# Stacked attention operands of two layers: each read back from DRAM in one DMA, with the repeats made by the writes

## The chip, the cores and the metric

The kernel runs on the 8 cores of one Trainium2 chip. Each core holds one batch element (512 tokens of width 128) and all weights, and the cores don't talk to each other. The metric is the device time in microseconds of the slowest core.

## The reference

Two transformer layers with adaptive layer norm, in float32, for x of shape (8, 512, 128). Cut to what matters:

```
# layer 0
h = layernorm(x) * (1 + ca) + sa
xn = layernorm(h) * ln_g + ln_b
q, k, v = xn @ Wq + bq, xn @ Wk + bk, xn @ Wv + bv        # 16 heads of 8
pos = relative_shift(einsum('bihd,jhd->bhij', q + v_bias, pe @ Wp))
attn = softmax((einsum(q + u_bias, k) + pos) * 8 ** -0.5)
x = x + ga * ((attn @ v) @ Wo + bo)
x = x + gb * moe(layernorm(x) * (1 + cb) + sb)            # 2 shared experts, 8 experts, top 2
# layer 1
h = layernorm(x) * (1 + ca) + sa
q, k = h @ Wq.T * 8 ** -0.5, h @ Wk.T                     # 16 half-heads of 8, causal
w = softmax(causal(q k)) ; w = w[:, :, 0] - lam * w[:, :, 1]
x = x + ga * (rmsnorm(w @ v) * (1 - LAMBDA_INIT)) @ Wo.T
x = x + gb * (expert 0 of the second mixture, then a layer norm)
```

The scores q k are sums over 8 products only, and they need float32 accuracy.

## The kernel before, in words

TensorE multiplies bf16 here, so a float32 `q` and `k` are each split into three bf16 parts: part 1 is the rounded value, part 2 the rounded rest, part 3 the rounded rest of that. Six of the nine products of parts matter. A head has 8 dimensions, so six products fill 48 rows of the contraction: `qs[0:48, head, token]` and `ks[0:48, head, token]` are stacks whose rows pair the right parts, and one matmul of them gives a head's scores. Rows 64 to 67 carry the negated row maxima. `wps`, the weight of the positions, is stacked in the same way.

The parts come out of `part_q` and `part_k` with one partition for each (dimension, head). The stack wants one partition for each (product, dimension) and the heads side by side. The kernel turns one into the other through scratch tensors in DRAM. `send_parts` writes six parts from SP's queue (L269), in the order q1, k1, q2, k2, q3, k3, each when ScalarE (L411) has rounded it; between them VectorE forms the rests (L404). `load_stacks` waits until the three parts of q are written, then reads the q stack of the first four heads, then the k stack of these, then q and k of the other twelve (L262). `load_stack` does each with three DMAs: 24 rows (part 1 of q three times, or parts 1, 2, 3 of k), 16 rows, 8 rows.

The order of the rest around it. SP's queue is strictly in order: the loads of the inputs, three writes of `wp_part` (L292), the three reads of `wps`, the writes and reads of q and k, then the weights of the experts into a ring of four buffers (L308).

First layer: `front_t` ends with small matmuls; then `rotate` (L590) waits for `wps`, for the first q stack, and for ScalarE's last copy of `late`. VectorE turns each result into `rot_c` and `rot_s` (L729), GpSimd adds them (L951), ScalarE rounds (L1010). `row_scores` (L609 to L623) then gives one bank for each (head, block of 128 queries), VectorE merges the diagonal (`pick_max`, L739) and takes the maximum (`maximum`, L745). The first set of four heads does this alone; sets 2 to 4 do it between the `key_scores` of the set before.

Second layer: behind q, k and v 28 filler matmuls (`keep_warm`, L223) run, and then `row_scores` of `heads1_t` (L1407), which waits for both first stacks. VectorE takes the masked maxima (L1481), they are transposed (L1414), negated (L1492) and copied to `qs` (L1495). Then each step s issues `row_scores` of the next set ahead of `key_scores` (L1423) of this one, and the first of the next set waits for the stacks of the other twelve heads. All waits on DMAs count 16 for each DMA:

```
if n == 1 and m == 0:
    pe.wait_ge(others_in["q1"], 16 * SPLIT)
    pe.wait_ge(others_in["k1"], 16 * SPLIT)
```

Of the kernel before, what the change touches and what calls it, by code (L numbers as in the profile page):

```python
# [22 lines left out]
BF16 = mybir.dt.bfloat16  # L23
# [6 lines left out]
P = 128  # L30
S = 512
# [4 lines left out]
H = SETS * GH  # L36
DH = 8
HV = 8
DV = 16
SPLIT = 3  # L40
KC = 6 * DH
KM = 64
STACK_GROUPS = ((0, 3), (3 * DH, 2), (5 * DH, 1))
HID = 512
# [30 lines left out]
def build(nc, a, out):  # L75
    with ExitStack() as ctx:
# [38 lines left out]
        rows = sb("rows", [1, ROWS_W])  # L115
        row = {n: rows[:, i:i + w] for n, (i, w) in ROWS.items()}
# [52 lines left out]
        wps = sb("wps", [P, H, 2 * P], BF16, front)  # L169
# [70 lines left out]
        others_in = {n: sem(f"{n}_others_in") for n in ("q", "k", "q1", "k1")}  # L240
        wp_d = nc.dram_tensor("wp_d", [SPLIT, P, 2 * P], BF16, kind="Internal").ap()
        parts_d = {n: nc.dram_tensor(f"{n}_d", [SPLIT, P, S], BF16, kind="Internal").ap() for n in ("q", "k", "q1", "k1")}
        f_pool = Steps("f_pool", "ks_zero", "wps_zero", "qs_zero", "val_zero", "xn_pad", "edge_pad", "a_pad_0", "a_pad_1",
# [9 lines left out]
        f_pe = Steps("f_pe", "mod_rows0", "pos_bias", "b_turn", "q", "k", "v", "v_next", "mod_rows1", "late", "edge")  # L253
        def load_stack(queue, dst, scratch, by_rest, heads, loaded):

            width = dst.shape[2]
            for i, (row, n) in enumerate(STACK_GROUPS):
                if by_rest:
                    src = scratch[0:n].rearrange("r (d h) s -> d r (h s)", d=DH)
                else:  # L260
                    src = scratch[i].rearrange("(d h) s -> d (h s)", d=DH).unsqueeze(1).broadcast_to([DH, n, H * width])
                queue.dma_start(dst[row:row + n * DH, heads, :],  # L262
                                src[:, :, heads.start * width:heads.stop * width]).then_inc(loaded, 16)

        def send_parts(queue, acts, tag, order):

            for name, i in order:
                queue.wait_ge(acts.sem, acts.at(f"{name}_{i + 1}"))
                queue.dma_start(parts_d[name + tag][i], (part_q if name == "q" else part_k)[i][:, :]  # L269
                                ).then_inc(parts_out[name + tag], 16)  # L270

        def load_stacks(queue, tag):

            for heads, landed in ((slice(0, GH), first_in), (slice(GH, H), others_in)):
                for name, dst in (("q", qs), ("k", ks)):
                    queue.wait_ge(parts_out[name + tag], 16 * SPLIT)
                    load_stack(queue, dst, parts_d[name + tag], name == "k", heads, landed[name + tag])

        def front_sp(sp):
# [10 lines left out]
            for i in range(3):  # L290
                sp.wait_ge(f_act.sem, f_act.at(f"wp_{i + 1}"))
                sp.dma_start(wp_d[i], wp_part[i][:, :]).then_inc(parts_out["wp"], 16)  # L292
            sp.wait_ge(parts_out["wp"], 16 * SPLIT)
            sp.wait_ge(f_pool.sem, f_pool.at("wps_zero"))
            load_stack(sp, wps, wp_d, True, slice(0, H), wps_loaded)
            sp.wait_ge(f_pool.sem, f_pool.at("qs_zero"))
# [278 lines left out]
        def heads0_t(pe):  # L575
            mm = nc.tensor.matmul

            def rotate(n, h):

                for k in range(2):  # L580
                    item = 2 * h + k
                    wait_from(pe, max_used, n_max * n + item - (1 if n else 3))
                    if n == 0 and item == 0:
                        pe.wait_ge(wps_loaded, 16 * SPLIT)
                        pe.wait_ge(first_in["q"], 16 * SPLIT)
                        pe.wait_ge(f_act.sem, f_act.at("late"))
                    if n == 1 and item == 0:
                        pe.wait_ge(others_in["q"], 16 * SPLIT)
                        pe.wait_ge(others_in["k"], 16 * SPLIT)
                    mm(max_bank_of(n, item)[:, :], wps[:, GH * n + h, k * P:(k + 1) * P], qs[:, GH * n + h, :],  # L590
                       start=True, stop=True).then_inc(max_ready, 1)

            def row_scores(n, h, ib):
# [4 lines left out]
                if n == 0 and h == 0 and ib == 0:  # L598
                    pe.wait_ge(first_in["k"], 16 * SPLIT)
                    pe.wait_ge(f_act.sem, f_act.at("pe_hi"))  # L600
                    pe.wait_ge(f_dve.sem, f_dve.at("q"))
# [789 lines left out]
        def heads1_t(pe):  # L1391
            mm = nc.tensor.matmul

            def row_scores(n, m):
                h, ib = m // NB, m % NB
                hh, dst = GH * n + h, bank[EXP_BANKS + m % MAX_BANKS]
                if n == 0 and m == 0:
                    pe.wait_ge(first_in["q1"], 16 * SPLIT)
                    pe.wait_ge(first_in["k1"], 16 * SPLIT)
                    pe.wait_ge(rows_cleared, 1)  # L1400
                    pe.wait_ge(d_act.sem, d_act.at("v"))
                if n == 1 and m == 0:
                    pe.wait_ge(others_in["q1"], 16 * SPLIT)
                    pe.wait_ge(others_in["k1"], 16 * SPLIT)
                wait_from(pe, m1_used, UNITS * n + m - MAX_BANKS + 1)
# [417 lines left out]
```

## Time and profile before

| what | us |
|---|---|
| median of 3 runs | 356.92 (355.46 to 359.12) |
| the profiled execution's own time | 356.88 |
| its span on the slowest core (7) | 355.1 |
| spans of the eight cores | 349.3 to 355.1 |
| busy: PE, DVE, ACT, POOL | 315.4, 242.0, 152.1, 83.8 |

The profile is of one execution, on core 7; a span runs from the first to the last instruction of a core. PE is TensorE's matmuls, PEld its weight loads, DVE VectorE, ACT ScalarE, POOL GpSimd, SP the engine that issues the DMAs. PEclk is the TensorE clock that was granted, as a share of 2.4 GHz.

### The profile page before, as it was taken

What the parts mean: (1) busy time and instruction counts of PE and PEld (TensorE: products, weight loads), DVE (VectorE), ACT (ScalarE), POOL (GpSimd) and SP (SyncE); (2) the same over time, 40 slices, a digit from 0 to 9 for tenths busy, and PEclk for the clock granted to TensorE, in tenths of its full rate; (3) what the DMA queues carried; (4) which work ended last, traced back from release to release, by engine and by line L of the source; (5) the groups of instructions that cost most, each with busy time, mean ns of one, the idle gap of its engine ahead of it and who ended that gap; (6) DMA issues with size and microseconds to landing.
All of it is one profiled execution on the core that took longest, in us unless ns stands there. A gap on an engine that the chain in (4) does not pass through costs nothing.

```text
span 355.1 us, 5688 instructions; the slowest of 8 cores (349.3 to 355.1 us)
## 1 busy us (share of the span) xinstructions
PE 315.4 (89%) x2189; PEld 171.0 (48%) x2189; DVE 242.0 (68%) x657; ACT 152.1 (43%) x299; POOL 83.8 (24%) x85
## 2 busy tenths in 40 slices
PE   2866989999999999997979999999894888887993
PEld 1353545764576457654635444444441234333553
DVE  3876998767886788634635667889861888854443
ACT  2671104334433443443523676787340056656120
POOL 6606617225622663230350000000100000000000
PEclk9997999999999999998999699999999599999898
DMA  7643700122002201220100052000123400000001
GB/s 170 213 139 107 182 8 0 31 48 73 4 30 61 61 0 31 61 59 3 30 2 0 0 184 57 0 3 0 48 70 109 100 1 2 0 2 1 3 0 30
DMA packets 8694, 17.05 MB, mean 48 GB/s; under 512 B 1177, under 2 KB 4513, under 8 KB 8170
## 3 DMA queue, kind: packets, MB, share of 16 engines
q1 hardware_dynamic: 8666, 16.68, 16.8%
q8 instruction: 17, 0.28, 0.3%
q14 instruction: 11, 0.09, 0.1%
HBM read 14.63 MB, written 2.05 MB: 47 GB/s over the span
## 4 chain that ended last, share of the span: by engine, by line
PE 69%; DVE 16%; ACT 6%; DMA 4%; issue 3%; SPq 1%; POOL 0%; DVEq 0%; ACTq 0%; POOLq 0%
PE bank L647 15%; PE bank L672 5%; PE bank L651 4%; PE bank L609 3%; PE bank L1435 3%; PE bank L1423 3%; PE bank L1230 3%; PE bank L223 3%; DVE row_max L745 3%; PE bank L1231 3%; PE bank L1232 2%; DVE bank L1481 2%; PE bank L1246 2%; PE bank L1244 2%; PE bank L1245 2%
## 5 line engine op out<-in xcount | busy, mean ns | idle before, releaser
L1027 ACT ACTIVATE prob<-bank 128x512 f32<-128x512 f32 x64 | 38.3, 598 | 78.8 <-DVE bank L773 78.5
L647 PE MATMUL bank<-a_lo,pe_hi 128*128 128x128 bf16 (+3 forms) x176 | 46.9, 267 | 0.0
L647 PE MATMUL bank<-a_hi,pe_hi 128*128 128x128 bf16 (+3 forms) x176 | 46.4, 268 | 0.0
L647 PE MATMUL bank<-a_hi,pe_lo 128*128 128x128 bf16 (+3 forms) x176 | 46.1, 266 | 0.0
L745 DVE TENSOR_REDUCE row_max<-bank 128x1 f32<-128x512 f32 x64 | 44.0, 689 | 1.7
L1584 ACT ACTIVATE prob<-bank 128x512 f32<-128x512 f32 (+3 forms) x64 | 25.7, 438 | 33.6 <-PE bank L1424 32.7
L1481 DVE CUSTOM_DVE_ANT_0 bank<-bank,band 128x128 f32<-128x128 f32 (+1 forms) x64 | 29.4, 522 | 12.8 <-PE bank L1407 12.6
L1182 DVE TENSOR_TENSOR hid_lo<-hid,hid_hi 128x512 bf16<-128x512 f32 x40 | 27.4, 690 | 10.4 <-ACT hid_hi L1203 9.9
L773 DVE COPY_PREDICATED bank<-pick,bank 128x128 f32<-128x128 uint32 x64 | 18.6, 291 | 22.2 <-PE bank L647 21.8
L1210 ACT ACTIVATE hid<-bank,up_b 128x512 f32<-128x512 f32 x40 | 26.9, 696 | 15.7 <-PE bank L1232 15.6
L223 PE MATMUL bank<-pe_hi,identb 128*128 128x512 bf16 x119 | 31.0, 407 | 0.0
L739 DVE COPY_PREDICATED bank<-pick,bank 128x128 f32<-128x128 uint32 x64 | 18.4, 289 | 11.6 <-PE bank L622 11.6
L651 PE MATMUL bank<-qs,ks 128*128 128x512 bf16 x64 | 24.6, 385 | 0.2 <-DVE qs L767 0.2
L609 PE MATMUL bank<-ks,qs 128*128 128x512 bf16 x64 | 24.4, 382 | 0.2
L1407 PE MATMUL bank<-ks,qs 128*128 128x128 bf16 (+1 forms) x64 | 18.1, 336 | 6.6 <-issue 5.8
L951 POOL TENSOR_TENSOR a_full<-rot_c,rot_s 128x512 f32<-128x512 f32 x16 | 20.3, 1272 | 12.1 <-DVE rot_s L729 12.1
L647 PEld LDWEIGHTS bank<-a_lo,pe_hi 128*128 128x128 bf16 x176 | 17.5, 100 | 9.0 <-issue 0.3
L1423 PE MATMUL bank<-qs,ks 128*128 128x512 bf16 (+3 forms) x64 | 18.1, 303 | 2.9 <-ACT prob L1584 2.7
L970 POOL TENSOR_TENSOR down_lo<-ring,down_hi 128x512 bf16<-128x512 f32 x10 | 11.6, 1157 | 38.3 <-ACT down_hi L1014 38.3
L956 POOL TENSOR_TENSOR a_lo<-a_full,a_hi 128x512 bf16<-128x512 f32 x16 | 17.9, 1126 | 10.0 <-ACT a_hi L1010 10.0
L1674 POOL TENSOR_TENSOR x_bias<-x_tok,mod_rows 128x512 f32<-128x512 f32 x1 | 1.3, 1262 | 80.5 <-DVE x_tok L1642 80.5
L647 PEld LDWEIGHTS bank<-a_hi,pe_lo 128*128 128x128 bf16 x176 | 17.4, 99 | 4.6 <-issue 0.3
(298 smaller groups left out, 707.7 us busy)
## 6 DMA issues: line engine op xcount, KB each, us to landing
ring<-in_up_w SPq DMA_DIRECT2D x10, 256.0 KB, 2.6
ring<-in_down_w SPq DMA_DIRECT2D x10, 256.0 KB, 2.6
w_all<-w_d SPq DMA_DIRECT2D x2, 1024.0 KB, 6.8
q_d<-part_q SPq DMA_DIRECT2D x6, 128.0 KB, 2.2
k_d<-part_k SPq DMA_DIRECT2D x6, 128.0 KB, 1.9
late<-in_late SPq DMA_DIRECT2D x1, 740.0 KB
qs<-q_d SPq DMA_DIRECT2D x2, 288.0 KB
ks<-k_d SPq DMA_DIRECT2D x2, 288.0 KB
```

The source lines that it names most:

```text
L223: nc.tensor.matmul(dst[:, :], identb[:, :], pe_hi[:, 0:S], start=True, stop=True)
L609: mm(dst[:, :], q_blk, ks[:, hh, :], start=True, stop=False, skip_group_check=True)
L647: product = mm(out_ap, pe_part[:, table + j0:table + j0 + P], a_part[par][:, h, cols], start=False, stop=last and i == 2, skip_group_check ...
L651: mm(dst[:, :], k_blk, qs[:, hh, :], start=True, stop=False, skip_group_check=True)
L745: ve.tensor_reduce(row_max[:, m // NB, m % NB:m % NB + 1], max_bank_of(n, n_rot + m)[:, :], AX_X, ALU.max).then_inc(max_used, 1)
L951: nc.gpsimd.tensor_tensor(a_full[h][:, :], rot_c[h % 2][:, :], rot_s[h % 2][:, :], ALU.add).then_inc(a_full_ready, 1)
L1027: nc.scalar.activation(prob[jb % 2][:, h, :], exp_bank[u % 2][:, :], ACT.Exp, scale=SCALE).then_inc(exp_used, 1)
L1182: nc.vector.tensor_tensor(hid_lo[i % 2][:, c, :], hid[i % 2][:, c, :], hid_hi[i % 2][:, c, :], ALU.subtract).then_inc(hid_rest, 1)
L1210: nc.scalar.activation(hid[i % 2][:, c, :], bank[c][:, :], ACT.Gelu, bias=up_b[:, EXPERTS[i], c:c + 1]).then_inc(gelu_done, 1)
L1423: mm(dst[:, j0:S], ks[:, hh, j0:j0 + P], qs[:, hh, j0:S], start=True, stop=False, skip_group_check=True)
L1481: ve.tensor_tensor_reduce(out=scores, in0=scores, in1=band1[:, S - w:], scale=1.0, scalar=-3.0e38, op0=ALU.add, op1=ALU.max, accum_out=row ...
L1584: nc.scalar.activation(prob1[jb % 2][:, h, jb * P:S], bank[u % EXP_BANKS][:, jb * P:S], ACT.Exp, scale=SCALE).then_inc(e1_used, 1)
```

## The change

The scratch tensors take the shape of the stack: 48 rows (product and dimension), 16 heads, the tokens. `send_part` writes a part to every product that has it, with one DMA: q part 1 three times, part 2 twice, part 3 once, and k and `wp` likewise, so that a stack's scratch is written in three DMAs as before but with 768 KB instead of 384. Each stack (or the first four heads of it, or the other twelve) is then read by one DMA of 48 rows instead of three of 24, 16 and 8. The waits count 16 instead of 48. The products stand in another order on the rows (`PRODUCTS` lists q part and k part), which lets a regular step reach all copies of a part.

The words that go with the change speak further of q being split first, and of row maxima of sets 2 to 4 in the first layer by one VectorE operation with a mask of 640 columns that GpSimd builds. The diff holds nothing of these; this is all of it, but for the same count in seven waits:

```
-STACK_GROUPS = ((0, 3), (3 * DH, 2), (5 * DH, 1))
+PRODUCTS = ((2, 0), (0, 1), (0, 0), (0, 2), (1, 0), (1, 1))
+COPIES = {"q": ((1, 1, 3), (4, 1, 2), (0, 1, 1)), "k": ((0, 2, 3), (1, 4, 2), (3, 1, 1))}
...
-        wp_d = nc.dram_tensor("wp_d", [SPLIT, P, 2 * P], BF16, kind="Internal").ap()
-        parts_d = {n: nc.dram_tensor(f"{n}_d", [SPLIT, P, S], BF16, kind="Internal").ap() for n in ("q", "k", "q1", "k1")}
+        wp_d = nc.dram_tensor("wp_d", [KC, H, 2 * P], BF16, kind="Internal").ap()
+        parts_d = {n: nc.dram_tensor(f"{n}_d", [KC, H, S], BF16, kind="Internal").ap() for n in ("q", "k", "q1", "k1")}
...
-        def load_stack(queue, dst, scratch, by_rest, heads, loaded):
-
-            width = dst.shape[2]
-            for i, (row, n) in enumerate(STACK_GROUPS):
-                if by_rest:
-                    src = scratch[0:n].rearrange("r (d h) s -> d r (h s)", d=DH)
-                else:
-                    src = scratch[i].rearrange("(d h) s -> d (h s)", d=DH).unsqueeze(1).broadcast_to([DH, n, H * width])
-                queue.dma_start(dst[row:row + n * DH, heads, :],
-                                src[:, :, heads.start * width:heads.stop * width]).then_inc(loaded, 16)
+        def send_part(queue, scratch, side, i, part, sent):
+
+            first, step, n = COPIES[side][i]
+            rows = scratch.rearrange("(r d) h s -> r (d h) s", d=DH)[first:first + step * (n - 1) + 1:step]
+            queue.dma_start(rows.rearrange("n p s -> p n s"),
+                            part[:, :].unsqueeze(1).broadcast_to([P, n, part.shape[1]])).then_inc(sent, 16)
...
-                queue.dma_start(parts_d[name + tag][i], (part_q if name == "q" else part_k)[i][:, :]
-                                ).then_inc(parts_out[name + tag], 16)
+                send_part(queue, parts_d[name + tag], name, i, (part_q if name == "q" else part_k)[i], parts_out[name + tag])
...
-                    load_stack(queue, dst, parts_d[name + tag], name == "k", heads, landed[name + tag])
+                    queue.dma_start(dst[0:KC, heads, :], parts_d[name + tag][:, heads, :]).then_inc(landed[name + tag], 16)
...
-                sp.dma_start(wp_d[i], wp_part[i][:, :]).then_inc(parts_out["wp"], 16)
+                send_part(sp, wp_d, "k", i, wp_part[i], parts_out["wp"])
...
-            load_stack(sp, wps, wp_d, True, slice(0, H), wps_loaded)
+            sp.dma_start(wps[0:KC, :, :], wp_d[:, :, :]).then_inc(wps_loaded, 16)
...
-                    pe.wait_ge(others_in["q1"], 16 * SPLIT)
-                    pe.wait_ge(others_in["k1"], 16 * SPLIT)
+                    pe.wait_ge(others_in["q1"], 16)
+                    pe.wait_ge(others_in["k1"], 16)
```

## Rows read from the trace of the kernel before

**Rows 1.** The page's chain that ended last, by engine.

```profile
PE 69%; DVE 16%; ACT 6%; DMA 4%; issue 3%; SPq 1%; POOL 0%; DVEq 0%; ACTq 0%; POOLq 0%
```

**Rows 2.** List of waits: engine, line, releaser: total us, times, longest.

```profile
PE bank L1407 <- issue: 5.8, 2, 4.8
PE bank L590 <- DMA qs<-q_d: 5.6, 1, 5.6
```

**Rows 3.** Chain, 20 to 36 us: start us, us, what.

```profile
22.23 2.58 DMA q_d<-part_q
...
24.83 0.68 SPq L262
...
26.24 2.48 DMA qs<-q_d
```

**Rows 4.** Timeline, first layer: start us, us, engine line operation.

```profile
16.59 2.10 SPq L262 DMA_DIRECT2D wps<-wp_d  x3
18.80 0.33 SPq L269 DMA_DIRECT2D q_d<-part_q  x1
...
26.24 0.58 SPq L262 DMA_DIRECT2D qs<-q_d  x1
...
28.81 3.25 PE L590 MATMUL bank<-qs,wps 128*128 128x512 bf16 x7 [5.58 <-DMA qs<-q_d]
...
34.08 0.40 SPq L308 DMA_DIRECT2D ring<-in_up_w  x1
```

**Rows 5.** Windows, first layer: us, busy of each engine, PEclk, DMA share, GB/s.

```profile
25.00:26.00 1.00, 0.00 (x0) 0.00 (x0) 0.50 (x2) 0.90 (x1) 0.02 (x1) 0.50 0.00 0
26.00:27.00 1.00, 0.00 (x0) 0.00 (x0) 0.00 (x0) 0.00 (x0) 1.00 (x1) 0.50 0.26 90
27.00:28.00 1.00, 0.00 (x0) 0.00 (x0) 0.00 (x0) 0.00 (x0) 1.00 (x1) 0.50 0.29 107
```

**Rows 6.** Chain, 260 to 292 us.

```profile
265.49 1.72 DMA q_d<-part_q
...
284.15 0.93 issue
```

**Rows 7.** Timeline, second layer.

```profile
262.66 0.33 SPq L269 DMA_DIRECT2D q_d<-part_q  x1
...
262.83 6.21 PE L223 MATMUL bank<-pe_hi,identb 128*128 128x512 bf16 x28
...
273.88 6.53 PE L1407 MATMUL bank<-ks,qs 128*128 128x128 bf16 x16 [4.84 <-issue]
...
281.83 0.61 PE L1414 MATMUL bank<-identb,max_pad 128*128 128x128 bf16 x4
...
283.20 0.68 DVE L1495 COPY qs<-neg_max 4x2048 bf16<-4x2048 bf16 x1
```

**Rows 8.** Windows of 1 us, second layer.

```profile
262.00:263.00 1.00, 1.00 (x10) 0.92 (x9) 0.86 (x2) 0.75 (x2) 0.00 (x0) 1.00 0.00 0
...
265.00:266.00 1.00, 1.00 (x6) 0.48 (x5) 0.59 (x1) 0.84 (x2) 0.00 (x0) 1.00 0.60 206
...
274.00:275.00 1.00, 1.00 (x5) 0.24 (x3) 0.75 (x5) 0.00 (x0) 0.00 (x0) 0.54 0.61 188
275.00:276.00 1.00, 0.88 (x3) 0.21 (x2) 1.00 (x3) 0.00 (x0) 0.00 (x0) 0.50 0.40 123
...
282.00:283.00 1.00, 1.00 (x6) 0.54 (x5) 0.52 (x1) 0.00 (x0) 0.00 (x0) 0.50 0.38 74
283.00:284.00 1.00, 1.00 (x3) 0.15 (x1) 0.85 (x2) 0.00 (x0) 0.00 (x0) 0.50 0.01 0
```

**Rows 9.** Core 4: its fillers on the timeline, and a window of 2 us.

```profile
261.71 2.54 PE L223 MATMUL bank<-pe_hi,identb 128*128 128x512 bf16 x11
...
266.00:268.00 2.00, 0.00 (x0) 0.00 (x0) 0.00 (x0) 0.00 (x0) 0.00 (x0) 0.76 0.46 135
```

**Rows 10.** Window of 2 us in which `w_all` is loaded.

```profile
210.00:212.00 2.00, 2.00 (x11) 0.90 (x10) 1.19 (x2) 2.00 (x5) 0.00 (x0) 1.00 0.98 389
```

More of the change, by code:

```diff
@@ L583, in rotate @@
                     if n == 0 and item == 0:
-                        pe.wait_ge(wps_loaded, 16 * SPLIT)
-                        pe.wait_ge(first_in["q"], 16 * SPLIT)
+                        pe.wait_ge(wps_loaded, 16)
+                        pe.wait_ge(first_in["q"], 16)
                         pe.wait_ge(f_act.sem, f_act.at("late"))
                     if n == 1 and item == 0:
-                        pe.wait_ge(others_in["q"], 16 * SPLIT)
-                        pe.wait_ge(others_in["k"], 16 * SPLIT)
+                        pe.wait_ge(others_in["q"], 16)
+                        pe.wait_ge(others_in["k"], 16)
                     mm(max_bank_of(n, item)[:, :], wps[:, GH * n + h, k * P:(k + 1) * P], qs[:, GH * n + h, :],
@@ L598, in row_scores @@
                 if n == 0 and h == 0 and ib == 0:
-                    pe.wait_ge(first_in["k"], 16 * SPLIT)
+                    pe.wait_ge(first_in["k"], 16)
                     pe.wait_ge(f_act.sem, f_act.at("pe_hi"))
@@ L1397, in row_scores @@
                 if n == 0 and m == 0:
-                    pe.wait_ge(first_in["q1"], 16 * SPLIT)
-                    pe.wait_ge(first_in["k1"], 16 * SPLIT)
+                    pe.wait_ge(first_in["q1"], 16)
+                    pe.wait_ge(first_in["k1"], 16)
                     pe.wait_ge(rows_cleared, 1)
```

## Prediction

> **What bounds the kernel now.** I read four views in this order. The page's chain says which engine sets the end: TensorE, at 69% of it, with VectorE at 16% and DMA at only 4% [rows 1]. So a change of DMAs is worth nothing outside the few places where TensorE stands still for one, and the list of waits says where these are: 5.6 us before L590, put down to the load of `qs`, and 5.8 us in two waits before L1407, which no releaser explains [rows 2]. These are the two hand-offs, one in each layer, where `q` and `k` go as three bf16 parts through a scratch tensor in DRAM and come back stacked on 48 partitions. The timeline gives their course, and the windows give what the DMA engines did meanwhile.
>
> First layer [rows 3 to 5]: the last q part is written at 22.23 and that write ends 2.58 us later. Three reads follow, each 0.58 to 0.68 us of issue, the third lands at 28.72, and TensorE starts at 28.81. From there to 35 us VectorE's rotations and GpSimd's sums hold the pace, then VectorE's row maxima; TensorE runs there at the lower clock level (granted 0.50, 1.2 GHz) and is still ahead. So whatever comes off the landing of `qs` comes off the layer, one to one.
>
> Second layer [rows 6 to 8]: the last q write at 265.49 takes 1.72 us, three q reads and three k reads are issued from 267.23 to 271.31, and TensorE starts at 273.88, when the k stack of the first set is there. The 28 fillers of L223 ended at 269.04. A second wait of 0.93 us ends at 285.08. The only thing that `row_scores(1, 0)` can lack there is the stack of the other sets: VectorE's last step (`qs`, 283.20 and 0.68 us) was over at 283.88, the fillers were over at 284.15, and data still flowed in the window 282 to 283, then no more.
>
> **The change part by part.** The diff touches only the scratch layout, the writes, the reads and the counts waited for. The words also speak of q split first, of one VectorE operation for the maxima and of a mask: no line of the diff moves a write in the order "for i, for name", adds an operation or a mask. I count those at zero.
>
> *Reads.* In each layer 12 reads of the q and k stacks become 4, and for `wps` 3 become 1. The issue of a read costs 0.68 us for 24 partitions and 0.58 for 8, so it hardly follows the size; along that slope one of 48 partitions costs 0.8, while a ring load of 128 partitions costs 0.40 [rows 3, 4]. I take 0.7. What counts is when the data is there. In the first layer nothing flows from 25 to 26, 90 KB in the next microsecond and 107 in the one after (a GB/s over a microsecond is a KB), and these 197 KB are the 192 KB of the stack; so data starts 1.3 us after the first issue, and the landing is counted 0.7 us after it ends [rows 3, 5]. One read of 192 KB then takes 1.3 + transfer + 0.7. For the transfer the rows give two ends: 128 GB/s, which is what the two large stacks made (2 x 576 KB in the 9 us from 274 to 283), and 344, which the part writes make per fully busy share (206 / 0.60) [rows 8]. I take 190, nearest to the best microsecond of reads alone (188): 1.0 us. So 3.0 us instead of 3.89 (24.83 to 28.72): 0.9 saved, 0.4 by the slow end, 1.3 by the fast one. In the second layer two stacks are wanted: q data from 1.3 to 2.3, k data to 3.3, and 0.7 gives 4.0 against 6.56 (267.23 to 273.79): 2.5 saved, with ends 1.6 and 3.3.
>
> A rule speaks against more than that. The Trainium skill, SBUF — State Buffer, section "Door 1: The DMA port swizzle", says that partitions 0 to 63 reach no more of SBUF's DMA ports than 0 to 31 do, eight of sixteen, for 218 GB/s at best. The stack has 48. By that rule the transfer takes 0.9 us and the first layer's term is 1.0; the trace agrees so far that no microsecond of reads alone passed 188 GB/s.
>
> *Writes: twice the bytes.* A part goes out three times, twice or once: 6 x 128 KB for each of q and k instead of 3 x 128, still in three DMAs. The number of issues stays; a ring load of 256 KB was issued in 0.40 us, so the issue of 0.33 may grow by 0.1, and SP has gaps of that size between them [rows 4, 7]. But the reads wait for the last write, and this now stands behind 1,024 KB of others (q 384 and 256, k 384 and 256) where before it stood behind 512. Queue for the second layer, at 344 KB/us, with data starting 0.7 us after the issue (nothing flows in 262 to 263 after the issue at 262.66) [rows 7, 8]: q1 done at 264.5, k1 at 265.6, q2 at 266.4, k2 at 267.1, q3 at 267.5; before, q3 was done by 266.6 and had 0.6 us to its receipt (267.21). So q is ready at 268.1, which is 0.9 later, and k at 268.5, in time for its read. At 250 KB/us the delay is 2.4; half of 0.9 if writes and receipts overlap better than this. First layer: issues at 18.80, 20.25, 20.77, 21.62, 22.23, and the `wps` read sits in the same engines until about 20. Its three issues (2.10 us) held SP until 18.69, while the first part was ready at 18.18; now the q write goes 0.6 earlier. At the same rate q3's data ends at 24.4 instead of 23.8 or so: 0.7 late with rounding up, ends 0.3 and 2.0. The `wps` parts add 192 KB in a stretch where the loads fill the engines (share 0.95 to 1.0); they end 0.6 us later, at about 16, and nothing on the path reads them then: `load_late` is wanted at 19.1, `wps` at 28.
>
> *The other sets' stacks.* They are issued at 269.6 and 270.3 instead of 271.37 and 273.41, and even at the old 128 GB/s are there by 281, before 283.9. The 0.93 us wait goes [rows 6]; what is late next is VectorE's `qs` and the fillers, which end within 0.3 us of each other. In the first layer they are needed at 49.2 and flow had ended at 45: nothing. The ring loads of the weights move up by 5 us and find their readers asleep: nothing.
>
> *The clock.* TensorE's idle stretch in the second layer shrinks from 4.84 us to 3.2 (269.04 to 272.2). The grant fell to 0.50 in that stretch or at its end, and on core 7 it stayed there past 283 [rows 8]; on core 4, whose fillers ended at 264.25, it fell at 267.0 (0.76 over the two microseconds from 266), 2.8 us in, on core 7 only after 5.0, and the other six lie between or near these [rows 9]. So with 3.2 us it more often stays at 2.4 GHz. VectorE holds the pace of the maxima (busy 1.00 from 275 to 281), so a full clock gives only the first matmul, and the four products that transpose the maxima, whose 0.61 us would nearly halve [rows 7]: 0.3 us.
>
> **Sum.** First layer 0.9 - 0.7 = 0.2; second 2.5 - 0.9 = 1.6; the wait 0.9; clock 0.3: 3.0 us. The profiled execution took 356.88 (span 355.1 and 1.8 around it), by chance the median of the three runs, 356.92. So 353.9 us.
>
> **Rivals.** (1) The writes are the new bound. The place is the last q write, the price the backlog before it. The gain of 5.1 us (0.9 + 2.5 + 0.9 + 0.3 + the 0.5 of an earlier first write) is used up when the delays reach about 2.5 us each, that is below 240 KB/us. At the reads' 128 KB/us the 1,152 KB take 9 us, q is late by 4 to 5 us in each layer, and the kernel ends at 356.9 + 9 - 4.3 = 361.6. For it: eight cores write at once, and each copy goes to another row of the scratch. Against it: 0.49 to 0.60 of share moved 167 to 206 GB/s, so there is room. (2) The clock falls all the same. Then 0.3 goes, and the first key scores run at 1.2 GHz as on core 4, which uses up most of the 0.9: 355.0. (3) The single read spreads over more engines than the three did. The shares in reads alone stay between 0.38 and 0.64 while loads reach 0.98 [rows 8, 10]. If that was the limit, transfers run at the fast end: 1.3 + 3.3, with delays of 0.3 and 0.6, the wait and 0.5 of clock: 5.1 us, 351.8. The Trainium skill, DMA: Bandwidth & Descriptors, "Why a DMA increments its semaphore by 16 and not by 1", has a rule for it: the number of engines is the largest up to 16 that divides both sides' slowest dimension, here 8 before and 16 after. (4) The change doesn't do what it says: one read issues as long as the three together (2.0 us). Then only the wait is gained and the delays stay: 356.9 + 1.6 - 0.9 = 357.6.
>
> **How the numbers follow.** Forecast (352.9 to 355.0) 0.50; (1) 0.10, of which half is only near zero; (2) 0.16; (3) 0.18; (4) 0.06. Eight in ten: from 351.2, which takes in nearly all of the third case, to 357.0, which leaves out the fourth and most of the first. A measurement of this kernel can tell about 1% from no change, 3.6 us: faster by more than that is the third case and a third of the forecast's, 0.35; slower is the bad half of the first and a rest, 0.06; within it 0.59.
>
> **What the new profile would show.** Twelve q and k reads become four per layer, as single issues of 0.4 to 0.8 us; each layer's reads begin 0.7 to 0.9 us later after the last q write than before (2.58 and 1.72 us grow to some 3.3 and 2.6); `qs` lands 3.0 us after its issue; TensorE starts at 28.6 and 4.0 us after the first read of the second layer; the wait before the second set's L1407 is gone; the grant stays 1.00 behind the fillers. If write delays are over 2 us, or the read takes over 3.6, the forecast is wrong; if the idle stretch goes and the span doesn't, something that I count as covered (VectorE's order in the rotations, GpSimd's `pe_lo` until 28.1) stands in its place.

## The result, and the profile after

The kernel after takes 360.58 us (median), the kernel before, in the same rounds, 357.4. The ratio is 1.0084, with a 95% interval of 1.0068 to 1.0099. 0.84% of 357.4 is 3.0 us, lost where 3.0 were to be gained; that is less than the 1% that the prediction called the same, but the interval leaves out 1, and the time lies above both ranges of the prediction (352.9 to 355.0, and eight in ten 351.2 to 357.0). The profiled execution took 360.73, its span 358.7 on core 7. Some executions are some 5% longer or more, with a lower granted clock on some of the cores; the ratios leave them out.

The chain by engine shows at once where it went: DMA 7% of the chain instead of 4% [rows 1].

```profile
PE 67%; DVE 15%; DMA 7%; ACT 6%; issue 2%; SPq 0%; POOL 0%; DVEq 0%; ACTq 0%; POOLq 0%
```

The list of waits of core 7 (engine, line, releaser: total us, times, longest) has the same two hand-offs (L586 and L1403 are L590 and L1407 of before), both longer, and the second now as one wait, not two [rows 2]:

```profile
PE bank L586 <- DMA qs<-q_d: 7.8, 1, 7.8
PE bank L1403 <- issue: 7.1, 1, 7.1
```

The chain of core 7 in the first layer [rows 3] and the second [rows 6]; columns start, us, what:

```profile
22.27 5.21 DMA q_d<-part_q
27.48 0.02 issue
27.49 3.54 DMA qs<-q_d
```

```profile
267.72 5.16 DMA q_d<-part_q
272.90 3.52 DMA qs<-q_d
276.42 1.92 issue
```

The last q write takes 5.2 us where it took 2.58 and 1.72. The timeline shows the reads [rows 4, 7]: four DMAs instead of twelve, 0.32 to 0.42 us of issue each, so all four stand in the queue within 1.7 us.

```profile
27.49 0.32 SPq L273 DMA_DIRECT2D qs<-q_d  x1
27.86 0.42 SPq L273 DMA_DIRECT2D ks<-k_d  x1
28.32 0.42 SPq L273 DMA_DIRECT2D qs<-q_d  x1
...
31.12 3.24 PE L586 MATMUL bank<-qs,wps 128*128 128x512 bf16 x7 [7.80 <-DMA qs<-q_d]
...
265.06 6.21 PE L224 MATMUL bank<-pe_hi,identb 128*128 128x512 bf16 x28
...
272.90 0.32 SPq L273 DMA_DIRECT2D qs<-q_d  x1
...
278.33 2.23 PE L1403 MATMUL bank<-ks,qs 128*128 128x128 bf16 x7 [7.07 <-issue]
```

The windows of core 7 give the rate at which the writes flow [rows 8]. The last three numbers of a line are PEclk, the busy share of the core's 16 DMA engines and GB/s; over a window of 1 us, GB/s are KB, and I write KB/us below.

```profile
22.00:23.00 1.00, 1.00 (x10) 1.00 (x11) 0.97 (x3) 0.84 (x3) 0.00 (x0) 1.00 1.07 184
...
24.00:25.00 1.00, 0.00 (x0) 0.00 (x0) 1.00 (x2) 1.00 (x5) 0.00 (x0) 0.50 1.11 216
...
266.00:267.00 1.00, 1.00 (x6) 0.41 (x5) 1.00 (x2) 0.84 (x2) 0.00 (x0) 1.00 1.06 318
267.00:268.00 1.00, 1.00 (x6) 0.49 (x5) 0.73 (x2) 0.84 (x3) 0.00 (x0) 1.00 1.12 213
268.00:269.00 1.00, 1.00 (x7) 0.45 (x5) 0.00 (x0) 0.95 (x2) 0.00 (x0) 1.00 1.09 204
...
276.00:277.00 1.00, 0.00 (x0) 0.00 (x0) 0.00 (x0) 0.00 (x0) 0.00 (x0) 0.67 1.13 209
277.00:278.00 1.00, 0.00 (x0) 0.00 (x0) 0.00 (x0) 0.00 (x0) 0.00 (x0) 0.50 1.27 197
```

The engines are more than full (share 1.1; a share counts the time that the packets took, and can pass 1) and move 184 to 216 KB/us, where the forecast took 344. In the second layer one microsecond of 318 comes first, then it falls while the same DMAs are in flight. The cores 0 and 1, 2 and 3, 4 and 5, 6 and 7 turn out to be pairs: what one writes depends on whether the other writes too. Core 6, the partner of core 7, wrote at the same time, and the two together made 438 and 424:

```profile
267.00:268.00 1.00, 1.00 (x6) 0.41 (x5) 0.09 (x1) 0.88 (x2) 0.00 (x0) 1.00 1.14 225
268.00:269.00 1.00, 1.00 (x5) 0.49 (x5) 0.00 (x0) 0.22 (x1) 0.00 (x0) 1.00 1.11 220
```

Core 4 of the same execution, alone in its pair at that time (core 5 issued its first write at 266.19 and moved nothing before 267), never falls:

```profile
265.00:266.00 1.00, 1.00 (x7) 0.44 (x5) 0.04 (x1) 0.93 (x2) 0.00 (x0) 1.00 1.02 343
266.00:267.00 1.00, 1.00 (x6) 0.45 (x5) 0.00 (x0) 0.18 (x1) 0.00 (x0) 1.00 1.03 342
```

One core's span mixes the change with the scatter of the stretch between the hand-offs (232.8 to 236.9 us from core to core, before and after alike), so I compare means over the eight cores, read from each core's timeline. "Write" is from the issue of the last q write to that of the first q read, "read" from there to TensorE's first matmul on the stack, "rest" from that matmul of the second layer to the end. The experiments, which are told below, are in the same table. Each ratio is against the kernel before in the same rounds; the kernel after was timed in one set of rounds only, so its ratio and an experiment's are compared across rounds.

| kernel | write, 1st | read, 1st | TensorE starts | write, 2nd | read, 2nd | rest | mean span | ratio of times (95%) |
|---|---|---|---|---|---|---|---|---|
| before | 2.22 | 4.09 | 28.75 | 1.75 | 6.47 | 80.95 | 352.9 | 1 |
| after | 5.54 | 3.71 | 31.27 | 4.49 | 5.00 | 79.98 | 355.9 | 1.0084 (1.0068 to 1.0099) |
| e7_once_more | 3.22 | 3.71 | 29.36 | 1.78 | 5.47 | 80.15 | 351.4 | 0.9988 (0.9959 to 1.0016) |
| e4_sink | 2.79 | 4.27 | 30.89 | 2.05 | 5.29 | 80.28 | 355.6 | 1.0092 (1.0056 to 1.0128) |
| e2_plain | 4.18 | 3.75 | 31.48 | 3.28 | 5.24 | 79.93 | 356.6 | 1.0091 (1.0062 to 1.0119) |
| e3_three_reads | 5.46 | 3.73 | 31.72 | 4.92 | 4.88 | 83.84 | 360.8 | 1.0186 (1.0145 to 1.0227) |
| e8_hold_others | 5.00 | 3.74 | 30.94 | 4.18 | 4.43 | 80.63 | 355.9 | 1.0137 (1.0078 to 1.0196) |
| e10_even_slots | 2.95 | 3.98 | 29.46 | 3.85 | 4.78 | 79.74 | 353.1 | 1.0023 (0.9994 to 1.0051) |
| e11_odd_slots | 3.21 | 3.69 | 29.20 | 3.68 | 5.41 | 79.77 | 353.1 | 1.0022 (0.9981 to 1.0062) |
| e5_after_q_first | 4.19 | 3.70 | 29.25 | 4.35 | 5.28 | 79.82 | 353.5 | 1.002 (0.9997 to 1.0043) |
| e9_hold_q_first | 4.15 | 3.70 | 29.04 | 4.64 | 4.38 | 81.47 | 354.9 | 1.0047 (1.002 to 1.0074) |
| v1_act_reads | 2.04 | 5.36 | 29.68 | 1.77 | 8.75 | 80.14 | 356.2 | 1.0087 (1.0057 to 1.0118) |
| v2_q_first | 3.65 | 4.08 | 28.54 | 1.79 | 6.36 | 81.00 | 352.7 | 1.0015 (0.9986 to 1.0044) |
| v3_both | 3.64 | 4.33 | 29.21 | 1.82 | 8.54 | 80.06 | 359.1 | 1.0148 (1.0116 to 1.018) |
| v5_q_read_early | 2.56 | 4.12 | 27.84 | 1.78 | 6.72 | 80.44 | 352.2 | 0.9978 (0.9954 to 1.0002) |
| v6_v5_act_l1 | 2.63 | 4.13 | 27.40 | 1.76 | 5.75 | 84.75 | 354.7 | 1.0067 (1.0041 to 1.0093) |

From before to after: TensorE's start in the first layer +2.52 (write +3.32, read -0.38, the last q write issued 0.42 earlier), the stretch to the last q write of the second layer +0.15 (235.00 to 235.15; the table has no column for it), write +2.74, read -1.47, rest -0.97. The sum is +2.97; the mean span grew by 2.96.

### The profile page after: what moved, and what is told of

Read it like the earlier page. It is cut to its first block, busy times and chain, and to the rows that moved or that the text cites. A ratio compares the mean times of both kernels' runs of the same rounds, so it can differ in the third digit from the quotient of the medians.

```text
span 358.7 us, 5670 instructions; the slowest of 8 cores (352.7 to 358.7 us)
## 1 busy us (share of the span) xinstructions
PE 314.3 (88%) x2189; PEld 170.9 (48%) x2189; DVE 242.3 (68%) x657; ACT 152.2 (42%) x299; POOL 83.8 (23%) x85
## 4 chain that ended last, share of the span: by engine, by line
PE 67%; DVE 15%; DMA 7%; ACT 6%; issue 2%; SPq 0%; POOL 0%; DVEq 0%; ACTq 0%; POOLq 0%
PE bank L643 15%; PE bank L668 4%; PE bank L647 4%; PE bank L605 3%; PE bank L1431 3%; DMA q_d<-part_q 3%; PE bank L1419 3%; PE bank L1226 3%; DVE row_max L741 3%; PE bank L1227 2%; PE bank L1228 2%; DVE bank L1477 2%; DMA pos<-in_pos 2%; DMA qs<-q_d 2%; PE bank L1241 2%
## 5 line engine op out<-in xcount | busy, mean ns | idle before, releaser
L224 PE MATMUL bank<-pe_hi,identb 128*128 128x512 bf16 x119 | 29.7, 394 | 0.0
L1403 PE MATMUL bank<-ks,qs 128*128 128x128 bf16 (+1 forms) x64 | 18.5, 347 | 7.9 <-issue 7.1
```

The source lines that it names most:

```text
L224: nc.tensor.matmul(dst[:, :], identb[:, :], pe_hi[:, 0:S], start=True, stop=True)
```

## The experiments

Two questions: what makes the writes slow, and why the read saves so little.

**Each part written once.** The kernel leaves out the copies: the rows that they would fill hold zeros or the other operand's parts. For this q and k of a layer lie half over each other in one tensor, so the scratch also lies elsewhere than in the kernel after.

```
+        slots_d = [nc.dram_tensor(f"slots{i}_d", [9 * DH, H, S], BF16, kind="Internal").ap() for i in range(2)]
+        parts_d = {"q": slots_d[0][0:KC], "k": slots_d[0][3 * DH:], "q1": slots_d[1][0:KC], "k1": slots_d[1][3 * DH:]}
...
+            if part.shape[1] == S:
+                rows = scratch.rearrange("(r d) h s -> r (d h) s", d=DH)[3 + i]
+                queue.dma_start(rows, part[:, :]).then_inc(sent, 16)
+                return
```

> Each part of q and k is written once, in one plain DMA of 128 KB, and a stack is still read in one DMA of 48 rows; the rows that get no part hold zeros (written once at about 15 us) or parts of the other operand, so the scores are not the reference's. Theory W (the doubled bytes to DRAM are slow, because the two cores of a pair write at once): the last q write is back at 2.0 to 2.6 us (first layer) and 1.7 to 1.9 (second), from 5.2 each, TensorE starts at about 28.0 in the first layer and 6.9 us after the last q write in the second, kernel 354.0 to 355.0. Theory F (the form of the write is slow, a source repeated inside one DMA): the same. Theory R (the single read of 48 rows is what costs): the start stays late, within 0.5 us of the kernel before, 356.5 to 358.

Only cores 2, 3, 6 and 7 of its profile can be read. They took 1.7 to 1.9 us of write and 4.8 to 6.0 of read in the second layer, and 2.2 to 2.7 of write in the first. The same program again:

> The kernel after, with each part of q and k written once (128 KB) instead of three times, twice and once; the single reads of 48 rows stay. The rows that the missing copies would fill hold zeros or the other operand's parts, so the scores are not those of the reference. In the first go at this edit the cores of one die ran disturbed in the profile, and only four cores could be read. Theory (the ceiling of a pair of cores that both write to DRAM is what the change ran into, and a single read is worth little): last q write to first read is back at 2.2 to 2.5 us in the first layer and 1.7 to 1.9 in the second on all eight cores; first read to TensorE stays at 3.7 to 4.0 and 5.0 to 5.8; the wait before the second set is 0; the mean span is 1.5 to 2.5 us under that of the kernel before, 350.5 to 351.5, and the ratio of times 0.993 to 0.998. Rival (the bytes don't matter, the way that single reads and waits are laid out does): last q write to first read stays over 3 us in the second layer and the ratio is 1.003 or more.

The ratio is 0.9988, short of the 0.993 to 0.998 expected. In the second layer the write is 1.78 and the read 5.47, and the 0.58 us (mean of the cores) of wait for the other sets is gone: the reads alone are worth 1.0 there and the rest 0.8, in place of the 2.5 and 0.9 that were forecast. The write of the first layer missed the expectation, 3.22 where 2.2 to 2.5 were expected. The zero rows, 768 KB more, are sent at 15 to 16 us, ahead of the q parts, and the engines' share stays over 1 for some microseconds after; whether they are the reason isn't shown, as e1_once sends them too. In the second layer the rival, that bytes don't matter, falls. In the first this run can't tell the bytes from the place, as e10_even_slots will show.

**The same form and bytes, half of them into SBUF; and the same bytes in plain form.**

In e4_sink, on top of the edit of e1_once, the copies go to idle ring buffers:

```
+                if i < 2:
+                    sink = ring[i + (2 if side == "k" else 0)][:, :].bitcast(BF16).rearrange("p (n s) -> p n s", n=2)
+                    queue.dma_start(sink[:, 0:2 - i, :], part[:, :].unsqueeze(1).broadcast_to([P, 2 - i, S])
+                                    ).then_inc(sent, 16)
```

In e2_plain, the kernel after but for this, six plain writes stand for three:

```
+            for r in range(first, first + step * n, step):
+                queue.dma_start(scratch.rearrange("(r d) h s -> r (d h) s", d=DH)[r], part[:, :]).then_inc(sent, 16)
```

> As e1_once, and the repeats of parts 1 and 2 of q and k go out too, as DMAs of the same form (source repeated inside one DMA, rows of 1 KB, 2 x 128 and 1 x 128 KB), but into idle buffers of SBUF instead of DRAM. As many bytes and packets as after, half of them not to DRAM. The scores are again not the reference's. W: near e1_once, the last q write 2.5 to 3.3 us, kernel 354.5 to 356. F, or any limit of the DMA engines by packets: as after, last q write 4.5 to 5.2 us, kernel 359.5 to 361.

> The changed kernel, but each repeat is its own plain DMA of 128 KB (twelve writes for q and k instead of six). W: the same bytes in the same time, last q write to read 5 to 5.5 us, kernel 360.5 to 361.5. F: plain writes run at 340 GB/s each, last q write 2.5 to 3.3 us, kernel 356.5 to 358.

In e4_sink core 7 moves 374 to 379 KB/us (to DRAM and SBUF together), in the microsecond from 23 each of the four pairs 711 to 757, and the write is back at 2.79 and 2.05:

```profile
22.00:23.00 1.00, 0.68 (x6) 0.49 (x5) 0.97 (x2) 1.00 (x6) 0.00 (x0) 1.00 1.10 379
23.00:24.00 1.00, 0.00 (x0) 0.00 (x0) 1.00 (x2) 1.00 (x4) 0.00 (x0) 1.00 1.09 374
```

Its time is no better than after's, 1.0092 where 354.5 to 356 us were expected: each extra DMA is another issue on SP, and issues behind one another take 0.45 to 0.7 us there, so the last q write goes out at 23.82 instead of 22.03, and the stretch to the one of the second layer is 237.1 instead of 235.2. The plain writes have the same cost of issue and end no earlier: last q write at 23.55, plus 4.18, is 27.73, and in the kernel after 22.03 and 5.54 are 27.57. So it is neither the packets nor the repeated source, but bytes that go to DRAM: for the second layer that is shown, as e10_even_slots and e11_odd_slots write all of them to yet other places and stay at 3.85 and 3.68.

**Transfers alone**, on all eight cores, in phases that are waited for. The kernel leaves out the layers and passes x on.

> Not the layers at all, only transfers: all eight cores load x, run a row of DMA phases from SP's queue, each fenced by a wait for its end, twice over, and store x. A: twelve plain writes of 128 KB to DRAM. B: the same bytes in four DMAs with the source repeated three times. C: as B, into SBUF. D: one read of 48 rows of 12 KB to partitions 0 to 47. E: the same 576 KB to 128 partitions. F: 48 rows to partitions 64 to 111. G: 24 rows to partitions 0 to 23 beside 24 to 64 to 87. I: three reads of 24, 16 and 8 rows, formed as in the kernel before. W (DRAM writes of two cores share a ceiling): A and B alike, 200 to 230 KB/us while the flow is steady, 1,536 KB in 8 to 9.5 us, C at 340 or more, 5 to 6.5 us. F (the form is slow): A fast, B and C slow. For the reads, theory P (the partitions that a stack covers reach only a part of SBUF's ports): D and F alike, 150 to 220 KB/us, E well faster (under 4 us where D takes 4.5 to 6), G between them. Theory Q (the rows of 12 KB or DRAM are what limits): E as slow as D.

Times from the second pass, means of the eight cores: 1,536 KB by twelve plain writes to DRAM 7.9 us, by four writes with three repeats 7.3, by the same four into SBUF 6.4. In the first pass, where the cores of every pair start within a microsecond of each other, these are 8.7, 8.3 and 6.5. The flow into SBUF is 334 to 353 KB/us on both cores of each pair. To DRAM a pair starts at some 530 together with plain writes (share 0.80: SP issues one of 128 KB in 0.48 us, 267 KB/us a core) and 630 to 690 with repeats, falls to 410 to 430 or so, and a core whose partner is done is back at 334 to 350 in the next microsecond. 576 KB read by one DMA on partitions 0 to 47: 6.0 us; on 64 to 111: 6.1; by two DMAs of 24 partitions, from 0 and from 64: 5.6; spread over 128 partitions: 3.6; by three reads in the form of before: 8.3.

**Three reads of 24, 16 and 8 rows from the new scratch.**

```
+                    for r0, r1 in ((0, 24), (24, 40), (40, 48)):
+                        queue.dma_start(dst[r0:r1, heads, :], parts_d[name + tag][r0:r1, heads, :]
+                                        ).then_inc(landed[name + tag], 16)
```

> The changed kernel, repeats written as there, but each q and k stack read by three DMAs of 24, 16 and 8 rows. W: the writes stay at 5.2 us and the three issues come on top, TensorE 0.5 to 1 us later than after in the first layer and 1 to 1.5 in the second, kernel 361.5 to 363. R: the three reads are no slower than one, kernel 359 to 360.5.

The read takes 3.73 and 4.88, as with one DMA. Three such reads are issued in 1.23 us (mean), where those of before took 1.95 (2.10 for `wps` [rows 4]): so the dear issue belonged to the form of before (a source that repeats or is strided), not to the count. What the single read buys is the stacks of the other heads: with three, TensorE waits 2.91 us for them (mean) where with one it hardly waits, and the ratio is 1.0186.

**The order of the writes and the queue of the reads, in both kernels.** "q first" splits and sends the three parts of q ahead of k's in the first layer: v2 does this to the kernel before, e5 to the kernel after. v1 and v3 issue k's reads from ScalarE's queue in both layers, v3 with q first. v5 is v2 with the q read ahead of k's last write. v6 is v5 with k's reads of the second layer on ScalarE's queue, and there the reads of the other twelve heads wait for the first stacks. The lines of q first, and of the second queue in v1 and v3 for the second layer:

```
-            send_parts(sp, f_act, "", [(name, i) for i in range(SPLIT) for name in "qk"])
+            send_parts(sp, f_act, "", [(name, i) for name in "qk" for i in range(SPLIT)])
...
-            load_stacks(sp, "1")
+            load_stacks(sp, "1", "q")
...
+            load_stacks(act, "1", "k")
```

> The kernel before (parts written once, three reads per stack), but the six k reads of each layer are issued from ScalarE's queue beside SP's q reads. If issue time in series is what the reads cost in the second layer (six issues, 4.1 us, of which the k stack waits for all), TensorE starts there 1.5 to 2.5 us earlier and the 0.93 us wait for the other sets goes; the first layer stays (its wait is for q alone). Kernel 354 to 355. If the DMA engines or SBUF's side limit the reads, q and k share the rate and less than 1 us comes: 356 to 357.

> The kernel before, but in the first layer q's three parts are formed and written ahead of k's. The last q write goes out at 20.9 instead of 22.2, but the q reads stand behind k's last write (issued at about 23.3) on SP's queue: TensorE starts 1.0 to 1.4 us earlier if q's stack is all it waits for, kernel 355.5 to 356.3. If ScalarE's late or VectorE's pos_bias is next, under 0.5 us.

> v1_act_reads and v2_q_first together. The two act in different layers, so the gains add: 353 to 354 if each holds.

> The changed kernel with q first in the first layer. W: q's 768 KB then stand ahead of k's, its last write ends some 2 us after it goes out at 20.9 to 22, TensorE starts 2 to 3 us earlier than after, kernel 357.5 to 358.5; the second layer stays as after. If the writes' own form is slow whatever stands ahead: under 1.5 us, 359 to 360.

> v2_q_first with SP's order changed: the read of the first q stack is issued ahead of k's last write instead of behind it. In v2 the read waits 3.65 us behind the last q write on every core, where the write itself needs 2.0 to 2.3. If the landing of the q stack is all that TensorE waits for, it starts 1.0 to 1.6 us earlier than in v2, kernel 355.8 to 357.0. If something else is next (ScalarE's late, GpSimd's pe_lo until 28): under 0.5 us, 357 to 358.5.

> v5 and, in the second layer, k's reads from ScalarE's queue beside q's from SP's, but the reads of the other twelve heads wait until the first sets have landed (in v1 they flowed beside them). If v1 lost because the large reads took the engines from the first k set, read to TensorE is now 4.5 to 5 us instead of 6.5 (v1: 8.75), and the kernel gains 1 to 2 us on v5, 354 to 356. If two queues are slow in themselves, it is at 6.5 us or above and no better than v5.

The second queue hurts, against the expectation: with SP and ScalarE both issuing, the large q read goes out while k's first stack is still being read, and TensorE starts 8.75 us after the first read instead of 6.47. Timeline of v1, core 7:

```profile
267.22 4.01 SPq L262 DMA_DIRECT2D qs<-q_d  x6
...
267.93 4.73 ACTq L262 DMA_DIRECT2D ks<-k_d  x6
```

v6 holds the large reads back, and the read falls to 5.75, below the 6.47 of one queue, so two queues are not slow in themselves; but TensorE then waits 2.93 us (mean) for the other twelve heads, and the ratio is 1.0067. v3 was to add two gains and is the slowest of these, 1.0148: beside v1's loss, the k stack of its first layer comes late, for which TensorE waits 3.7 us (mean, L610; 5.01 on core 7).

q first takes before to 1.0015, no difference, since SP still issues k's writes ahead of the q read (write 3.65). With the q read ahead of k's last write, TensorE starts at 27.84, 0.7 earlier than in v2 where 1.0 to 1.6 were expected, and 0.9978 is the best of all kernels here, though its interval still holds 1. q first is worth more in the kernel after, 1.0084 to 1.002: k's 640 KB no longer stand ahead of q's last part, and TensorE starts 2.0 us earlier, as expected.

**The others' reads held back until both first stacks have landed.**

```
+                    if landed is others_in and name == "q":
+                        queue.wait_ge(first_in["q" + tag], 16)
+                        queue.wait_ge(first_in["k" + tag], 16)
```

> The kernel after, but the reads of the other twelve heads (576 KB each) wait until both stacks of the first four heads (192 KB each) have landed, in both layers. Theory (in the kernel after the four reads are issued within 1.7 us, so the large ones take the engines while the small ones are still under way, and this eats what the single read should save): first read to TensorE falls from 3.7 to about 3.0 in the first layer and from 5.0 to about 4.0 in the second; the others' stacks then land some 2 us later in the second layer, about when VectorE is done there, so 0 to 1.5 us of wait can come back; ratio 1.000 to 1.006. Rival (the single read of 48 partitions is slow by itself): first read to TensorE stays at 3.6 and 4.8 or more, and the time is that of the kernel after or worse, 1.008 to 1.013.

> The same with q split and written ahead of k in the first layer, which took the kernel after from 1.0084 to 1.002. Theory: the gain of the hold comes on top, 1 to 2 us, so 0.995 to 0.999, better than the kernel before. Rival: the hold gives nothing, 1.002 to 1.005.

> DMAs alone on all eight cores, each group waited for before the next, twice over; the output is not the reference's, only x is passed on. One read of 192 KB on 48 partitions; the same bytes by three reads; two single reads; four reads back to back as the kernel after, with the landings of the first two marked by small DMAs; the same in the form of the kernel before; 24 plain writes of 128 KB. Theory (sharing delays the first stacks): the single read alone takes 3.0 us from issue to landing, two take 4.0, and with the two large ones behind them the second lands after 5 or more; the three reads take 3.9 alone. Rival (the read is slow by itself): 3.6 alone and 5 for two, with or without the large ones. The 24 writes run at 330 to 350 KB/us each for the first microsecond or two and at 200 to 220 after that, as long as both cores of a pair write.

In the second layer the read falls from 5.00 to 4.43, half of what the theory expected; 0.43 and 0.96 us (e8, e9) of wait for the others' stacks come back, and neither kernel gains: 1.0137 against 1.0084, and with q first 1.0047 against 1.002. In the first layer nothing changes (3.74), against the theory. Alone (second pass, means of the eight cores) a read of 192 KB takes 2.90 us, three reads 3.89, two single ones 4.26. With the two large ones behind them the first lands after 3.56 and the second after 4.78. The timeline of core 5, second pass: the read, three reads, two, the first of four, and the marks of the landings (two small DMAs, each issued when a stack has landed):

```profile
66.40 0.32 SPq L55 DMA_DIRECT2D qs<-stack_d  x1
69.23 2.00 SPq L59 DMA_DIRECT2D qs<-stack_d  x3
73.19 0.31 SPq L55 DMA_DIRECT2D qs<-stack_d  x1
73.55 0.42 SPq L55 DMA_DIRECT2D ks<-stack_d  x1
77.86 0.30 SPq L55 DMA_DIRECT2D qs<-stack_d  x1
...
81.91 1.67 SPq L51 DMA_DIRECT2D tiny_d<-part  x2
```

**Where the rows lie.** That kernel ends with 24 plain writes of 128 KB, rows 0 to 23 of one tensor. In them the pair of cores 0 and 1 wrote 414 to 449 KB/us together for four microseconds and 737 in one soon after. The next kernel writes these rows again, three with each DMA, in five orders:

> Writes to DRAM alone on all eight cores, three rows of 128 KB in each DMA, in fenced phases, twice over: rows 0 to 23 forwards, rows 23 to 0 backwards, rows 6 to 17, rows 12 to 23, rows 0 to 11; only x is passed on, so the output is not the reference's. In the run of 24 plain writes before it both cores of a pair wrote 264 to 267 KB/us each for the first 0.8 MB, 200 to 230 for the next 0.9, 300 to 370 for some 0.7, and 210 again. Theory (the place in DRAM decides): backwards the fast stretch lies mirrored, rows 18 down to 13 fast and 12 down to 6 slow, and the phase of rows 6 to 17 starts slow, at 210 each, while that of rows 0 to 11 starts at 330. Rival (the bytes already under way decide, as a store that fills would): every phase starts at 330 each and falls to 210 after the first 0.8 MB, whichever rows it writes.

Both theories are half right. Every phase starts at some 330 each, whatever its rows, and falls to 210 after 0.5 MB. But forwards the rate rises again after 1.8 MB, backwards from 1.0 to 1.6 MB, in the phase of rows 6 to 17 after 0.9 MB, in that of rows 12 to 23 it doesn't fall before 0.9 MB, and in that of rows 0 to 11 it never rises: the rows from about 12 to 18 are fast in every order. Core 0, rows 6 to 17 (this view has two engines, then PEclk, DMA share, GB/s):

```profile
36.00:37.00 1.00, 0.00 (x0) 0.00 (x0) 1.00 1.11 319
37.00:38.00 1.00, 0.00 (x0) 0.00 (x0) 1.00 1.13 202
38.00:39.00 1.00, 0.00 (x0) 0.00 (x0) 1.00 1.11 204
39.00:40.00 1.00, 0.00 (x0) 0.00 (x0) 1.00 1.05 246
40.00:41.00 1.00, 0.00 (x0) 0.00 (x0) 1.00 1.08 350
```

Then the kernel after itself, with nothing changed but where the scratch lies:

```
-        parts_d = {n: nc.dram_tensor(f"{n}_d", [KC, H, S], BF16, kind="Internal").ap() for n in ("q", "k", "q1", "k1")}
+        slots_d = nc.dram_tensor("slots_d", [8 * KC, H, S], BF16, kind="Internal").ap()
+        parts_d = {n: slots_d[(2 * i + 0) * KC:(2 * i + 1) * KC] for i, n in enumerate(("q", "k", "q1", "k1"))}
```

This is e10_even_slots; e11_odd_slots has `(2 * i + 1) * KC:(2 * i + 2) * KC`.

> The kernel after with its four scratch tensors (768 KB each) placed in one tensor of 6 MB, at 0, 1.5, 3 and 4.5 MB of it, instead of side by side. Theory (the rows written decide how fast a pair of cores writes, beside the 0.5 MB that any burst gets at 330 KB/us each): with other rows the time from the last q write to its read differs from 5.5 and 4.5 us by more than 1 us in at least one layer, in this or the other placement. Rival (for these sizes the place makes no odds, the fast stretch of the rows was some 0.7 MB of 3): both within 0.7 us of the kernel after, ratio 1.006 to 1.011.

> The same at 0.75, 2.25, 3.75 and 5.25 MB of the tensor. Theory: one of the two placements differs by over 1 us in a layer from the kernel after. Rival: 5.5 and 4.5 us within 0.7, ratio 1.006 to 1.011.

The write of the first layer falls from 5.54 to 2.95 and 3.21, by more than the 1 us that the theory asked for, that of the second from 4.49 to 3.85 and 3.68, and the ratio from 1.0084 to 1.0023 and 1.0022. These ran in other rounds than the kernel after, but e2, e3 and e8, with the scratch where it has it, kept 4.2 to 5.5 us in the first layer in rounds of their own. In the first layer the place alone thus gives as much as e7_once_more got from half the bytes and another place. Core 6 of e11_odd_slots, at the time at which core 7 moves 326 and 358:

```profile
22.00:23.00 1.00, 0.93 (x8) 0.74 (x7) 0.97 (x2) 0.99 (x4) 0.00 (x0) 1.00 1.05 343
23.00:24.00 1.00, 0.00 (x0) 0.00 (x0) 1.00 (x2) 1.00 (x4) 0.00 (x0) 1.00 1.05 353
```

In the kernel after core 6 moved 230 and 196 in these two microseconds:

```profile
22.00:23.00 1.00, 0.79 (x7) 0.60 (x6) 0.97 (x2) 1.00 (x5) 0.00 (x0) 1.00 1.12 230
23.00:24.00 1.00, 0.00 (x0) 0.00 (x0) 1.00 (x2) 1.00 (x4) 0.00 (x0) 1.00 1.10 196
```

## Why the prediction was wrong

**The step that failed** is the term of the writes, 0.7 and 0.9 us of delay. Its queue was right in form and was priced at 344 KB/us for every core. Measured, the write grew by 3.32 and 2.74, over the 2 us that the prediction named as the sign of its being wrong. The rate came from a window in which this core moved 206 at a share of 0.60 [rows 8]. Its partner, which the prediction didn't look at, moved 197 at 0.59 in the kernel before:

```profile
265.00:266.00 1.00, 1.00 (x7) 0.45 (x5) 0.45 (x1) 0.84 (x2) 0.00 (x0) 1.00 0.59 197
```

Neither ran into anything there, though the two together already made 403; and the argument against rival 1, "there is room", looked at this core's share of its own DMA engines. What limits isn't in that share, and the partner draws on it: with both cores of a pair writing, 415 to 430 KB/us for the two. Where the price held, the forecast held as well: core 4, alone in its pair, had a write of 2.84 in the second layer, 1.1 more than before; the six cores that shared had 4.56 to 5.37. What came true is rival 1 (chance 0.10), at 184 to 216 KB/us, under its 240.

**Rival 1 is true of this place of the scratch.** With the scratch moved, the same writes cost 0.7 to 1.0 in the first layer (forecast 0.7) and 1.9 to 2.1 in the second (forecast 0.9), and even so neither kernel gains on the kernel before. It isn't told apart whether the rows themselves or the distance between q's and k's (0.75 MB in the kernel after, 1.5 MB in both others) does it. No row of the profile of before could show either.

**Reads, second term that was mis-sized.** 0.38 and 1.47 for the forecast 0.9 and 2.5. Alone, the read does what was worked out: 2.90 for 3.0, and the three reads 3.89, the number of [rows 3]. Two take 4.26 for 4.0. The rest is that all four are now in the queue within 1.7 us, so the large ones share the engines with the small: 0.66 for the first and 0.5 for the second. In the kernel before SP's slow issue kept them apart; that cover wasn't priced. With the large reads held back the second layer read falls by 0.57, about that size. Why the first layer stays at 3.7 even so, over the 3.6 that was to show the forecast wrong, is open; k's last write is still under way there. The issue was 0.32 to 0.42, under the 0.7 taken.

**Rival 3**, more engines: they are more busy (share 1.27 in the window from 277, where the reads of before stayed under 0.7 on this core) and move little more, 197 where the best microsecond of reads was 188 [rows 8]. The Trainium skill's rule on the number of engines (DMA: Bandwidth & Descriptors, "Why a DMA increments its semaphore by 16 and not by 1") is borne out in the share and not in the bytes. The Trainium skill's rule on ports (SBUF — State Buffer, "Door 1: The DMA port swizzle") points the right way: the same 576 KB take 3.6 us over 128 partitions and 6.0 over 48. The 218 GB/s that this section has for one half is passed in single microseconds, 283 on core 2 of the kernel after (from 274) and 369 on core 3 of b1_phases (onto partitions 64 to 111), while the whole read makes some 144, an estimate: 576 KB in 6.0 us less the 2.0 that the prediction took as fixed.

**The wait for the other sets** went as forecast: 0.93 on core 7, 0.58 as a mean, and none left but 0.23 on core 3; the whole rest shortened by 0.97. **Clock** (0.3): wrong, as the idle stretch grew instead of shrinking, from 4.67 to 5.93 in the mean where 3.2 was forecast. TensorE stood still for 7.07 us on core 7, the grant fell to 0.67 in 276 to 277 and 0.50 behind it. Core 4 stood for 4.3 and lost it too (0.61 in 273 to 274, 0.50 behind). **The earlier first write** came, 0.73 for 0.6, and drowned in the queue. **The rest**: 0.15 between the hand-offs, within the scatter.

## What to carry to other kernels

A backlog of writes to DRAM is not priced by what one core makes alone, nor by the room left in its own engines: look at the partner's window of the same microsecond, and add the two. A faster issue removes a spacing, too: ask which transfers now run beside the one that is waited for. And before a layout that writes more is given up, move its scratch tensor: here that alone was worth 0.6%, which was just enough to lose nothing.

## What the hardware showed that was not expected

- Writes to DRAM: 343 KB/us for a core whose partner doesn't write; 415 to 430 for the two cores of a pair together; 630 to 690 together for about the first 0.5 MB of each (530 where plain writes are issued no faster); and 650 to 740 together on some rows. Into SBUF both cores hold 334 to 353 each.
- The place in DRAM of four tensors of 768 KB changes a kernel of 357 us by 0.6%. The Trainium skill (DMA: Bandwidth & Descriptors, "Latency and other measured facts") tells of copies that slow down where rows lie a large power of two apart; the copies of one part lie 128 to 512 KB apart here, but e2_plain, which writes them one by one, was as slow, so no run here shows that rule at work.
- A second issuing queue made a hand-off of small and large reads slower, 8.75 us for 6.47; with the large reads held back it was faster, 5.75, and the large ones came late.
